# Latent attention over 8 cores: side results leave TensorE's banks by two engines, and the softmax guard becomes one unit

### What is the reference?

```python
xn = _layernorm(x)
q_c = rmsnorm(xn @ w_qa, g_qa)                       # 1536
q = (q_c @ w_qb).reshape(b, s, 32, 192)              # q_nope 128, q_rope 64
kv = xn @ w_kva                                      # k_c 512, k_rope 64
kst = (rmsnorm(k_c, g_kva) @ w_kvb).reshape(b, s, 32, 256)   # k_nope 128, v 128
q_rope, k_rope = rotated(q_rope), rotated(k_rope)    # k_rope is shared by the heads
attn = softmax((query @ key_s.T) * 192 ** -0.5)
x + (attn @ v) @ w_o + xn @ (U * S @ V.T).T
```

### What was edited?

Every unit now leaves its first bank by ScalarE and its second by VectorE. For the sums ScalarE takes the logarithm straight from PSUM; for perm it copies one half, which VectorE multiplies later in SBUF. The two guard units become one unit `g`: squares of queries and of keys are folded to half their width on VectorE (`query_fold`, `key_fold`), queries go to one bank and keys to the other. The guard moves from steps 54 to 57 to steps 60 and 61, its products to step 62, its root to step 63, and its bias to step 0 of the next head pair. A query unit of a head takes eight steps of three chunks where it took six of four. The constant of the bias goes from 30 to 60.

```diff
 SEQ = (2, 3, 4, 5, 6, 7, 0, 1)
-START = {0: ("rope", 0), 6: ("l", 1), 8: ("perm", 0), 10: ("V", 4), 12: ("V", 5), 14: ("K", 0),
+START = {0: ("rope", 0), 6: ("l", 1), 8: ("V", 4), 10: ("perm", 0), 12: ("V", 5), 14: ("K", 0),
          16: ("V", 6), 18: ("K", 1), 20: ("V", 7), 22: ("K", 2), 24: ("K", 3), 26: ("n", 0),
-         32: ("n", 1), 38: ("l", 0), 40: ("K", 4), 42: ("V", 0), 44: ("K", 5), 46: ("V", 1),
-         48: ("K", 6), 50: ("K", 7), 52: ("V", 2), 54: ("gq", 0), 56: ("gk", 0), 58: ("V", 3)}
-WIDE = ("perm", "l", "gq", "gk")
+         34: ("n", 1), 42: ("l", 0), 44: ("V", 0), 46: ("K", 4), 48: ("V", 1), 50: ("K", 5),
+         52: ("V", 2), 54: ("K", 6), 56: ("K", 7), 58: ("V", 3), 60: ("g", 0)}
 HEAD_START = (("rope", 0), ("n", 0), ("n", 1), ("perm", 0), ("K", 0), ("V", 0), ("K", 1), ("V", 1),
-              ("K", 2), ("K", 3), ("K", 4), ("K", 5), ("K", 6), ("K", 7), ("gq", 0), ("V", 2),
-              ("gk", 0), ("V", 3))
+              ("K", 2), ("K", 3), ("K", 4), ("K", 5), ("K", 6), ("K", 7), ("V", 2), ("g", 0), ("V", 3))
+STEPS = {"rope": 6, "n": 8}
 
 
 def steps_of(name):
 
-    return 6 if name in ("rope", "n") else 2
+    return STEPS.get(name, 2)
...
             def evict_second(name, who, k):
+
                 u = UNIT[name, who, k]
+                bank = unit_bank(u)[:, 512:1024]
                 e.wait_ge(S["sd_mm"], all_of(u))
-                e.tensor_copy(unit_home(name, who, k)[1], unit_bank(u)[:, 512:1024]
-                              ).then_inc(S["y_free"], 1)
+                if name == "l":
+                    if who >= 1:
+                        e.wait_ge(S["o_done"], who)
+                    e.tensor_copy(recip[:, 512:1024], bank).then_inc(S["y_free"], 1)
+                elif name == "perm":
+                    if who == 0:
+                        e.wait_ge(S["const_in"], 32)
+                    else:
+                        e.wait_ge(S["qrot_done"], who)
+                    e.tensor_tensor(qsin[:, 512:1024], bank, sin2[:, 512:1024], ALU.mult
+                                    ).then_inc(S["y_free"], 1)
+                elif name == "g":
+                    e.reduce_max(rk, bank.rearrange("p (h n) -> p h n", h=2), axis=AX.X
+                                 ).then_inc(S["y_free"], 1)
+                else:
+                    e.tensor_copy(unit_home(name, who, k)[1], bank).then_inc(S["y_free"], 1)
 
             def query_cos(p):
                 wait_unit_empty(e, UNIT["rope", p, 0])
@@ -653,34 +660,60 @@
                 e.tensor_tensor(qcos[:], qraw[:], cos2[:], ALU.mult).then_inc(S["qc_done"], 1)
 
             def query_rotate(p):
...
-                u = UNIT["perm", p, 0]
-                e.wait_ge(S["sd_mm"], all_of(u))
-                e.tensor_tensor(qsin[:], unit_bank(u), sin2[:], ALU.mult
-                                ).then_inc(S["w_free"], 1)
+                wait_unit_empty(e, UNIT["perm", p, 0])
+                e.tensor_tensor(qsin[:, 0:512], qsin[:, 0:512], sin2[:, 0:512], ALU.mult
+                                ).then_inc(S["qs_done"], 1)
                 e.wait_ge(S["qc_done"], p + 1)
-                e.wait_ge(S["w_free"], WIDES[u])
+                e.wait_ge(S["qs_done"], p + 1)
                 e.tensor_tensor(qr[p % 2][:], qcos[:], qsin[:], ALU.add
                                 ).then_inc(S["qrot_done"], 1)
 
             def rope_max(p):
+
                 e.wait_ge(S["ps_done"], p + 1)
                 if p >= 1:
-                    e.wait_ge(S["sd_mm"], all_of(UNIT["gq", p - 1, 0]))
+                    e.wait_ge(S["sd_mm"], all_of(UNIT["g", p - 1, 0]))
                 e.tensor_tensor(rfold[:], qsq2[:, 0:512], qsq2[:, 512:1024], ALU.max
                                 ).then_inc(S["rm_done"], 1)
-
-            def query_max(p):
-                t = qnope[p % 2]
-                wait_unit_empty(e, UNIT["n", p, 1])
+                e.wait_ge(S["rm_done"], p + 1)
+                e.tensor_tensor(rfold[:, 0:256], rfold[:, 0:256], rfold[:, 256:512], ALU.max
+                                ).then_inc(S["rf_done"], 1)
+
+            def query_squares(p, h):
+
+                wait_unit_empty(e, UNIT["n", p, h])
+                if h:
+                    e.wait_ge(S["qm_done"], 2 * p + 1)
+                else:
+                    e.wait_ge(S["rm_done"], p + 1)
+                t = qnope[p % 2][:].rearrange("q (b h n) -> q b h n", b=2, h=2)[:, :, h, :]
+                e.tensor_tensor(qsq2[:].rearrange("q (b n) -> q b n", b=2), t, t, ALU.mult
+                                ).then_inc(S["pq_done"], 1)
+
+            def query_max(p, h):
+                e.wait_ge(S["pq_done"], 2 * p + h + 1)
+                if p >= 1 and h == 0:
+                    e.wait_ge(S["qf_done"], p)
+                e.tensor_tensor(qfold[:, h * 512:h * 512 + 512], qsq2[:, 0:512], qsq2[:, 512:1024],
+                                ALU.max).then_inc(S["qm_done"], 1)
+
+            def halves(t, b):
+
+                return t[:].rearrange("q (h b n) -> q h b n", h=2, b=2)[:, :, b, :]
+
+            def query_fold(p):
+                e.wait_ge(S["qm_done"], 2 * p + 2)
                 if p >= 1:
-                    e.wait_ge(S["sd_mm"], all_of(UNIT["gq", p - 1, 0]))
-                e.wait_ge(S["rm_done"], p + 1)
-                e.tensor_tensor(qfold[:], t[:, 0:1024], t[:, 0:1024], ALU.mult
-                                ).then_inc(S["pq_done"], 1)
-                e.tensor_tensor(qsq2[:], t[:, 1024:2048], t[:, 1024:2048], ALU.mult
-                                ).then_inc(S["pq_done"], 1)
-                e.wait_ge(S["pq_done"], 2 * (p + 1))
-                e.tensor_tensor(qfold[:], qfold[:], qsq2[:], ALU.max).then_inc(S["qm_done"], 1)
+                    e.wait_ge(S["sd_mm"], all_of(UNIT["g", p - 1, 0]))
+                e.tensor_tensor(qf[:].rearrange("q (h n) -> q h n", h=2), halves(qfold, 0),
+                                halves(qfold, 1), ALU.max).then_inc(S["qf_done"], 1)
+
+            def key_fold(p):
+                e.wait_ge(S["km_done"], (NKN - 1) * (p + 1))
+                if p >= 1:
+                    e.wait_ge(S["sd_mm"], all_of(UNIT["g", p - 1, 0]))
+                e.tensor_tensor(kf[:].rearrange("q (h n) -> q h n", h=2), halves(kfold, 0),
+                                halves(kfold, 1), ALU.max).then_inc(S["kf_done"], 1)
...
             def guard_product(p):
+                wait_unit_empty(e, UNIT["g", p, 0])
+                e.reduce_max(rq, gqs[:].rearrange("p (h n) -> p h n", h=2), axis=AX.X
+                             ).then_inc(S["rq_done"], 1)
                 e.wait_ge(S["krm_done"], 1)
...
-                e.tensor_scalar(gbias[p % 2], gexp, -1.0, 30.0, ALU.mult, ALU.add
+                e.tensor_scalar(gbias[p % 2], gexp, -1.0, 60.0, ALU.mult, ALU.add
...
+                    if i == 0 and p >= 1:
+                        guard_bias(p)
                     if I % 32 == 2 and I >= 32:
                         evict_values(I // 32 - 1)
                         split_sums(I // 32 - 1)
                     done = ends(p, i)
-                    if done and done[0] not in WIDE:
+                    if done:
                         evict_second(*done)
                         if done[0] == "rope":
                             query_cos(p + 1)
-                    elif done and done[0] == "l":
-                        evict_sums(done[1])
-                    elif done and done[0] == "perm":
-                        query_rotate(p + 1)
-                    elif done and done[0] == "gq":
-                        longest("gq", p + 1, rq)
-                    elif done and done[0] == "gk":
-                        longest("gk", p + 1, rk)
-                        guard_product(p + 1)
                     if p + 1 < NPAIR:
-                        if i == 15:
+                        if i == 12:
+                            query_rotate(p + 1)
+                        elif i == 16:
                             rope_max(p + 1)
-                        elif i == 39:
-                            query_max(p + 1)
-                        elif i == 61:
-                            guard_bias(p + 1)
+                        elif i in (37, 44):
+                            query_squares(p + 1, i // 44)
+                        elif i in (39, 46):
+                            query_max(p + 1, i // 46)
+                        elif i == 50:
+                            query_fold(p + 1)
+                        elif i == 62:
+                            guard_product(p + 1)
                     before = ends(p, i - 2)
                     if before and before[0] == "K" and before[2]:
                         key_max(p + 1, before[2])
-                    if i == 14 and p >= 1 or i == 46:
+                        if before[2] == NKN - 1:
+                            key_fold(p + 1)
+                    if i == 14 and p >= 1 or i == 48:
                         normalize(2 * p - 1 if i == 14 else 2 * p)
...
```

(147 more changed lines are left out.)

2 lines of the change are left out of this document (removed).

### What did one profiled run look like?

One profiled execution on the slowest core, in us unless ns is written; L12 is line 12 of the kernel. 1 busy time (PEld: TensorE's weight loads), 2 busy tenths in 40 slices (PEclk: granted clock), 3 DMA queues, 4 the chain that ended last, 5 costly groups with the idle time before them and its releaser, 6 DMA issues.

```text
span 3228.2 us, 67792 instructions; the slowest of 8 cores (3224.3 to 3228.2 us)
## 1 busy us (share of the span) xinstructions
PE 3085.2 (96%) x24569; PEld 1576.2 (49%) x24569; DVE 2205.0 (68%) x2212; ACT 1712.6 (53%) x1874; POOL 74.2 (2%) x143
## 2 busy tenths in 40 slices
PE   6999999989999999999999999999999999999999
PEld 2444444445555555555555555555555444444444
DVE  3677756858888888888888888888888892000000
ACT  2566211057777777777777777777777780000000
POOL 1000000000000000000000000000000000000000
PEclk8999999999999999999999999999999999999999
DMA  9777434211011011011010010110110047776651
GB/s 158 122 122 120 66 67 78 48 25 26 8 23 29 8 23 26 12 23 23 12 26 16 18 26 8 23 29 8 23 26 12 18 106 173 144 141 142 147 124 53
DMA packets 43003, 184.23 MB, mean 57 GB/s; under 512 B 5056, under 2 KB 5056, under 8 KB 32192
## 3 DMA queue, kind: packets, MB, share of 16 engines
q0 software_dynamic: 19504, 130.59, 24.8%
q1 hardware_dynamic: 23184, 49.31, 4.6%
HBM read 285.81 MB, written 24.64 MB: 96 GB/s over the span
## 4 chain that ended last, share of the span: by engine, by line
PE 83%; DVE 7%; issue 4%; ACT 3%; DMA 1%; another core or an unknown queue 0%; DVEq 0%; POOL 0%; ACTq 0%; POOLq 0%
PE sdps L1129 19%; PE sps L1129 16%; PE outps L1380 14%; PE avps L1129 10%; PE kvps L1104 8%; PE kvps L1081 7%; DVE acc L742 4%; PE outps L1395 3%; PE sdps L1131 2%; ACT PT L1028 2%; PE sps L1131 2%; DMA w_kva<-wkva 1%; PE avps L1131 1%; DVE qsin L658 1%; DVE gbuf L706 1%
## 5 line engine op out<-in xcount | busy, mean ns | idle before, releaser
L1028 ACT ACTIVATE PT<-sps,gbuf 128x1024 bf16<-128x1024 f32 x1024 | 1138.4, 1113 | 364.1 <-PE sps L1131 310.8
L742 DVE TENSOR_TENSOR acc<-acc,PT 128x1024 f32<-128x1024 f32 x960 | 1172.5, 1221 | 77.0 <-ACT PT L1028 23.4
L1129 PE MATMUL sps<-qnope,kring 64*128 64x512 bf16 x2048 | 764.2, 376 | 13.2 <-ACT PT L1028 8.2
L1131 PE MATMUL avps<-PT,vring 64*128 64x512 bf16 x2048 | 770.6, 376 | 0.0
L1129 PE MATMUL avps<-PT,vring 64*128 64x512 bf16 x2048 | 769.1, 376 | 1.3 <-PE avps L1131 1.1
L1131 PE MATMUL sps<-qnope,kring 64*128 64x512 bf16 x2048 | 767.9, 377 | 0.0
L1380 PE MATMUL outps<-wo,oT 128*128 128x512 bf16 x2048 | 452.6, 379 | 0.0
L1131 PE MATMUL sps<-qr,kr 64*128 64x512 bf16 x1024 | 385.3, 376 | 0.0
L1129 PE MATMUL sps<-qr,kr 64*128 64x512 bf16 x1024 | 384.8, 376 | 0.0
L823 DVE TENSOR_TENSOR stage<-outps,xres 128x512 f32<-128x512 f32 x64 | 44.3, 692 | 495.6 <-PE outps L1380 410.4
L1129 PEld LDWEIGHTS avps<-PT,vring 64*128 64x128 bf16 x2048 | 190.5, 93 | 278.6 <-issue 195.8
(11 more groups left out here) (183 smaller groups left out, 3761.6 us busy)
## 6 DMA issues: line engine op xcount, KB each, us to landing
wo<-wo POOLq DMA_DIRECT2D x8, 4096.0 KB, 37.0
xb<-xt POOLq DMA_DIRECT2D x28, 1024.0 KB, 21.6
ring<-wqv POOLq DMA_DIRECT2D x20, 1024.0 KB, 9.8
wq_sb<-wq POOLq DMA_DIRECT2D x16, 1152.0 KB, 10.2
xres<-xo SPq DMA_DIRECT2D x64, 256.0 KB, 4.8
out<-stage SPq DMA_DIRECT2D x64, 256.0 KB, 3.6
uT<-u POOLq DMA_DIRECT2D x8, 1024.0 KB, 11.3
o_st<-oTt SPq DMA_DIRECT2D x30, 256.0 KB, 2.0
```

Of the source, the lines that this page charges most:

```text
L742: e.tensor_tensor(acc[:], PT[(J - 1) % 4][:] if J % 32 == 1 else acc[:], PT[J % 4][:], ALU.add).then_inc(S["acc_done"], 1)
L1028: e.activation(PT[I % 4][:], s_ps[:, I % 2 * 1024:(I % 2 + 1) * 1024], AF.Exp, scale=C.SCALE, bias=gbias[p % 2]).then_inc(S["exp_done"], 1)
L1129: m0 = e.matmul(to0, w0[0:64, :], x0[0:64, :], start=start, stop=stop, skip_group_check=True)
L1131: m1 = e.matmul(to1, w1[64:128, :], x1[64:128, :], start=start, stop=stop, skip_group_check=True)
```

### How fast was the old version?

| | |
|---|---|
| time before, median of 3 runs (lowest to highest) | 3278.34 us (3230.51 to 3486.79) |
| the profiled execution, its time | 3229.71 us |
| its span on the slowest core (all cores) | 3228.2 us (3224.3 to 3228.2) |
| busy TensorE / VectorE / ScalarE | 96% / 68% / 53% of the span |
| granted TensorE clock, mean of each core | 0.994 to 0.996 of full speed |
| busy in the attention, 1600 to 2400 us: TensorE / VectorE / ScalarE | 766.51 / 684.63 / 594.45 us of 800 |

### Faster or slower?

The kernel now needs 1.6% less time.

The changed kernel takes 3178.39 us (median of 4 runs, 3176.29 to 3179.02). Against the kernel before the ratio is 0.9837, with a 95% interval of 0.9825 to 0.9849: 1.6% faster, some 53 us. The profiled execution took 3178.17 us. Two of the four executions of the kernel before took 3278.34 and 3486.79 us, in a slower state that executions of several of these kernels show, and the ratio compares the other two with the change.

A forecast was written before the change was run, and what follows sets the result against it. In the attention TensorE was taken to stream with few gaps, mostly waiting for VectorE to empty the single side bank pair. 3230 - 70 - 7 + 25 = 3178, say 3180 us; range 3150 to 3222 us.

The forecast's parts named there:

- 70 us of TensorE waits removed: Attention: up to 70 us of TensorE's waits for VectorE to empty the side bank pair go, including the 15.7 us key wait.
- 7 us of guard matmuls removed: Guard: two matmul pairs fewer, 16 times at about 0.23 us a pair, give 7 us.
- 25 us of new cost at the end of each head pair: End of head pairs: 10 us for folded keys and 15 us for the guard's chain, both summed over all head pairs.
- Sums and permutation: Units behind sums and permutation: split over two engines, each costs what a narrow unit costs; waits of 24.7 and 6.5 us go.
- The query squares: Step 39: sums copy and three query products queue ahead of a key eviction; spreading them removes the 15.7 us key wait.
- The guard: Units behind the guard: its 22.7 us wait goes because each engine empties one bank, at a narrow unit's cost.
- The end of a head pair: Head pair's end: new costs, folded keys needed by the guard and its later chain before the next pair's first exponential, 25 us.
- the wait for folded keys: Behind the last value unit: eviction, key maximum and fold against 1.15 us of TensorE work; 0.6 us, 16 times, 10 us.
- the chain from guard to bias: Steps 60 to 63: reductions, root and bias queue behind 1.22 us additions before the next exponential; 1 us each, 15 us in all.
- The strongest way to slower: Head pair boundaries: guard chain stalls ScalarE about 6 us each, 90 us, giving 3250 us; slower by over 2% had chance 0.09.

### Why was the prediction right, and which of its terms were off?

The prediction said 3180 us, from three kinds of terms: 70 us of TensorE waits removed, 7 us of guard matmuls removed, and 25 us of new cost at the end of each head pair. The kernel took 3178.39 us, at 0.9837 of the time before.

**The main cause is that TensorE, which sets the pace of the attention, no longer waits for VectorE to empty its one side bank pair.** TensorE's waits in the attention, added up over the lines of the view, fell from 79 to 41 us (800 to 2650 us). Three parts of the change take a wait away each, and each was measured alone on the kernel before: one guard unit in place of two, with no unit behind it, 0.9921 (25 us, some 8 of them fewer matmuls); the split emptying of sums, permutation and guard units, 0.991 (29 us); the squares of the queries spread over several steps, 0.9952 (16 us). Undone alone in the changed kernel, the split is worth some 13 us.

**Sums and permutation: right in the main.** The prediction said that a unit emptied by two engines costs its follower no more than a narrow one. In the kernel before, VectorE emptied both banks of the sums and then of the permutation, with additions between (start us, duration us):

```profile
1333.40 1.22 DVE L714 COPY recip<-sdps 128x1024 f32<-128x1024 f32 x1
1334.53 2.54 DVE L742 TENSOR_TENSOR acc<-acc,PT 128x1024 f32<-128x1024 f32 x2
1336.99 1.22 DVE L658 TENSOR_TENSOR qsin<-sdps,sin 128x1024 bf16<-128x1024 f32 x1
```

After the change ScalarE takes its half at once, and VectorE its half in 0.68 us, but only behind its two additions, 0.64 us later:

```profile
1318.43 0.60 ACT L979 ACTIVATE recip<-sdps 128x512 f32<-128x512 f32 x1
```

```profile
1316.61 2.55 DVE L765 TENSOR_TENSOR acc<-acc,PT 128x1024 f32<-128x1024 f32 x2
1319.07 0.68 DVE L642 COPY recip<-sdps 128x512 f32<-128x512 f32 x1
```

That lag is what remains of the wait, 8.6 us in 15 instances, in the one of the two sums units that ends at step 7; in the other, which ends at step 43, the two engines start 0.02 us apart and no wait is listed. The prediction had counted all of it as gone. The permutation's wait goes by the split in the old order; in the new one it is gone without the split too (0.2 us), but TensorE then waits 7.3 us, in 15 waits, for exponentials at the same place, with the split as without. The prediction put that at nothing: it comes behind the reciprocal of the sums, which the change moves two steps forward on ScalarE. That the reciprocal is the reason is read from the order of ScalarE's instructions and was not tested.

**The query squares: right, and shown.** The prediction put the wait of 15.7 us at the key units down to a lump of VectorE work ahead of a key eviction. The kernel before shows it, first VectorE and then TensorE's wait:

```profile
1396.05 1.23 DVE L714 COPY recip<-sdps 128x1024 f32<-128x1024 f32 x1
1397.19 0.68 DVE L678 TENSOR_TENSOR qfold<-qnope 128x1024 bf16<-128x1024 bf16 x1
1397.79 0.68 DVE L680 TENSOR_TENSOR qsq<-qnope 128x1024 bf16<-128x1024 bf16 x1
1398.57 0.69 DVE L683 TENSOR_TENSOR qfold<-qfold,qsq 128x1024 bf16<-128x1024 bf16 x1
1399.18 2.55 DVE L742 TENSOR_TENSOR acc<-acc,PT 128x1024 f32<-128x1024 f32 x2
1401.65 0.68 DVE L646 CAST kring<-sdps 128x512 bf16<-128x512 f32 x1
```

```profile
1402.58 0.27 PE L1129 MATMUL sdps<-wv_sb,k_cnT 64*128 64x256 bf16 x1 [1.10 <-DVE kring L646]
```

Sums copy, three products and two additions lie between the end of one unit and the eviction of the next, which VectorE begins at 1401.65 us; TensorE then has waited 1.10 us. With the products spread and nothing else changed, that wait fell from 15.7 to 0.2 us in all, and the kernel ran at 0.9952.

**The guard: the gain came, for another reason than the one given.** The prediction counted its 22.7 us among the waits that the split removes. With the split emptying alone put into the kernel before, 18.9 us of them stayed: steps with a guard unit are short (1.29 and 1.30 us at steps 54 and 56, by the starts of the exponentials), an addition takes VectorE 1.22 us, and the split guard needs four reductions of 0.69 us where it needed two of 1.22. What removed the wait is that there is one unit and that no unit follows it: with one guard unit, emptied by VectorE alone, put into the kernel before, the wait was gone; 8.6 us of a new one, ahead of the guard itself, came in its place. In the changed kernel too the split does nothing for the guard: from its opening to step 1 of the next head pair, counted as in the table below, TensorE loses 2.54 us with the split and 2.31 us without.

**The end of a head pair: forecast too dear.** The prediction gave 10 us to the wait for folded keys and 15 us to the chain from guard to bias. VectorE and then TensorE's and ScalarE's waits at one boundary after the change:

```profile
1417.59 0.69 DVE L654 CAST vring<-sdps 128x512 bf16<-128x512 f32 x1 [0.21 <-PE sdps L1171]
1418.19 0.68 DVE L722 TENSOR_TENSOR kfold<-kfold,sqt 128x1024 bf16<-128x1024 bf16 x1
1419.05 0.43 DVE L715 TENSOR_TENSOR kf<-kfold 128x512 bf16<-128x512 bf16 x1 [0.17 <-DVE kfold L722]
1419.39 2.55 DVE L765 TENSOR_TENSOR acc<-acc,PT 128x1024 f32<-128x1024 f32 x2
1421.86 0.68 DVE L651 TENSOR_REDUCE gbuf<-sdps 128x2 f32<-128x512 f32 x1
1422.46 1.22 DVE L765 TENSOR_TENSOR acc<-acc,PT 128x1024 f32<-128x1024 f32 x1
1423.59 0.68 DVE L738 TENSOR_REDUCE gbuf<-gqs 128x2 f32<-128x512 f32 x1
1424.37 0.22 DVE L742 SCALAR_TENSOR_TENSOR gbuf<-gbuf,ncs 128x2 f32<-128x2 f32 x1
1424.70 0.16 DVE L745 SCALAR_TENSOR_TENSOR gbuf<-gbuf 128x1 f32<-128x1 f32 x1
1424.88 2.55 DVE L765 TENSOR_TENSOR acc<-acc,PT 128x1024 f32<-128x1024 f32 x2
1427.35 0.15 DVE L750 TENSOR_SCALAR gbuf<-gbuf 128x1 f32<-128x1 f32 x1
```

```profile
1419.62 0.37 PE L1169 MATMUL sdps<-qf,ones_bf 64*128 64x512 bf16 x1 [1.08 <-DVE kf L715]
```

```profile
1424.96 0.20 ACT L1002 ACTIVATE gbuf<-gbuf 128x1 f32<-128x1 f32 x1 [0.64 <-DVE gbuf L745]
...
1427.70 2.25 ACT L1067 ACTIVATE PT<-sps,gbuf 128x1024 bf16<-128x1024 f32 x2 [1.14 <-PE avps L1171]
```

Behind the last value unit VectorE evicts, takes the key maximum and folds, and TensorE waits 1.08 us where 0.6 had been estimated. The reductions, products and additions then run without a gap up to the bias at 1427.35 us, and the next head pair's exponentials begin at 1427.70 us. Each of the two waits was removed by itself. Doing the fold early removed the wait for the keys and gained nothing (0.9844): ScalarE's wait for the guard's product grew from 9.3 to 24.4 us. Using the bias of the head pair before shortened the attention by 7 to 8 us and left the wait for the keys. What both hang on is the same row of VectorE instructions; the two were not removed together, so the price of the whole row is not known. The three parts measured alone shorten a head pair by 1.13, 1.85 and 1.59 us (the split without its 0.31 us at the guard), 4.57 in all; the change shortens it by 3.80. That difference is not the price of the end either: 0.36 of the 0.77 us lie at steps 6 to 11, where the split alone takes 11.32 us and the change, with its wait for exponentials, 11.68.

**The sum came out by luck in part: two errors offset each other.** Rows of waits count only time with no matmul running, and so too little. One wait of the kernel before shows it:

```profile
1182.29 0.37 PE L1129 MATMUL avps<-PT,vring 64*128 64x512 bf16 x1
...
1183.27 0.27 PE L1129 MATMUL sdps<-wv_sb,k_cnT 64*128 64x256 bf16 x1 [0.58 <-DVE gbuf L706]
```

The row says 0.58 us, but the pairs start 0.98 us apart where 0.216 is usual, so 0.76 us were lost. Counted this way over all matmul pairs (time between starts beyond 0.216 us, or 0.109 us for those of half the width), TensorE's lost time and the time of the matmuls themselves make up the whole head pair (inner 14 head pairs, mean of all cores; steps by the starts of the exponentials):

| us | before | after | times 15 head pairs | forecast |
|---|---|---|---|---|
| lost from step 2 to the guard (sums, permutation, squares) | 5.62 | 3.72 | -28 | -47 |
| lost from the guard's opening to step 1 of the next head pair | 3.88 | 2.54 | -20 | +2 (25 less 22.7) |
| matmuls | 115.85 | 115.31 | -8 | -7 |

The first place gained 19 us less than forecast: 0.73 us a head pair are still lost behind the sums of step 7, and 0.66 us are lost at the new wait for exponentials at step 10. The second gained 20 us where a cost of 2 was forecast: with the guard at the end TensorE loses no more there than with one guard unit alone at steps 56 and 57 of the kernel before (2.54 and 2.48 us), and using the bias of the head pair before takes 0.5 us of it away. In the forecast's sum these steps had no cost of their own; in the kernel before TensorE already lost 1.47 us at steps 59 to 63, most of it with no side work to do. The forecast of the matmuls came out near although one guard unit needs three pairs fewer and two single half-width matmuls more, not two pairs fewer.

**The strongest way to slower did not happen.** ScalarE was to be held about 6 us at every boundary; it waited 9.3 us in 15 instances for the guard's product and 1.14 us at the first exponential shown above. That row names a values matmul, but the bias had ended only at 1427.50 us, and where the bias of the head pair before was used such a wait is not in ScalarE's list.

### What carries over to other kernels?

Where the engine that sets the pace waits for a single buffer to be emptied, ask what the emptying engine does just before, not only how long the emptying takes: of three waits of about the same size here, one needed half the emptying time, one needed other work moved out of the way, and one needed the buffer's next user moved. A wait at a place where several instructions of one engine stand in a row is not the price of that wait: test by removing it, since the next consumer of the same row may take it up.

### What did the runs show of the hardware that was not expected?

TensorE's rows of waits understate a pause: with matmuls recorded at 0.37 us and started every 0.216 us, a wait listed as 0.58 us moved the next start by 0.76 us. A loss can also be too short for the list: where the wait of 1.05 us behind the key unit was taken out, 0.17 of the 1.29 us lost stayed.
